# A decoder layer in fp32: the first scratch trip ahead of a weight load, and three reorderings inside the group loop

### What does this kernel compute?

```python
q = (query @ wq).reshape(bs, sq, HQ, DK).transpose(0, 2, 1, 3)
k = (key @ wk).reshape(bs, sk, HKV, DK)
v = (value @ wv).reshape(bs, sk, HKV, DV)
...
q = apply_rope(q, pos)
k = apply_rope(k, curr_seq_pos + jnp.arange(sk))
scores = jnp.einsum('bhqd,bhkd->bhqk', q, k) / scale
...
attn = jax.nn.softmax(scores + m[:, None, :, :], axis=-1)
out = jnp.einsum('bhqk,bhkd->bhqd', attn, v)
out = out.transpose(0, 2, 1, 3).reshape(bs, sq, HQ * DV)
return out @ wo
```

### What does the change do?

In SyncE's program the first trip, `spread(0, 0)`, is issued ahead of the load of the second half of group 1's WQ instead of behind it; in later groups nothing moves there. In VectorE's program of every group from 1 on, `q_cos(g, 2, 1)` and `row_max(g, 1)` stand ahead of `pt_turn(g - 1, 3)`; and in the loop (groups 1 to 6) `accumulate(g - 1, 4)` stands ahead of `row_inverse(g, 1)` and `k_cos(g + 1)`. In ScalarE's program `vw_hi(g, 2, 3)` stands ahead of `pt_hi(g - 1, 3)`. No instruction is added or taken away.

```diff
@@ SyncE, group loop
+                if g == 0:
+                    spread(0, 0)
                 sp.wait_ge(sm["wq_lo"], G * (g + 1) + 2)
                 load_wq(g + 1, 1)
-                spread(g, 0)
+                if g > 0:
+                    spread(g, 0)
                 spread(g, 1)
@@ ScalarE, group loop (and likewise in the last group)
                 q_copy(g, 2, 1)
+                vw_hi(g, 2, 3)
                 pt_hi(g - 1, 3)
                 wq_hi(g + 1, 0)
                 wq_hi(g + 1, 1)
-                vw_hi(g, 2, 3)
                 exps(g, 0)
@@ VectorE, group loop (the first part likewise in the last group)
                 vw_lo(g, 1, 7)
-                pt_turn(g - 1, 3)
                 q_cos(g, 2, 1)
                 row_max(g, 1)
+                pt_turn(g - 1, 3)
                 q_rot(g, 2, 0)
@@ VectorE, group loop
                 row_sum(g, 1)
+                accumulate(g - 1, 4)
+                row_inverse(g, 1)
                 k_cos(g + 1)
-                row_inverse(g, 1)
-                accumulate(g - 1, 4)
                 accumulate(g - 1, 5)
```

More of the change, by code:

```diff
@@ L1193, in _ @@
             q_copy(LAST, 2, 1)
+            vw_hi(LAST, 2, 3)
             pt_hi(LAST - 1, 3)
-            vw_hi(LAST, 2, 3)
             exps(LAST, 0)
@@ L1762, in _ @@
             vw_lo(LAST, 1, 7)
-            pt_turn(LAST - 1, 3)
             q_cos(LAST, 2, 1)
             row_max(LAST, 1)
+            pt_turn(LAST - 1, 3)
             q_rot(LAST, 2, 0)
```

### What did one profiled run look like?

The page is one execution under the profiler, slowest core; times in us unless marked ns, Lnnn a source line. Parts: engine busy times, 40 slices in busy tenths (PEclk is TensorE's granted clock), DMA queues, the critical chain, the costliest instruction groups (busy, mean ns, idle before and its releaser), DMA issues.

```text
span 476.1 us, 10793 instructions
## 1 busy us (share of the span) xinstructions
PE 460.5 (97%) x4056; PEld 378.9 (80%) x4056; DVE 391.3 (82%) x705; ACT 273.2 (57%) x483; POOL 312.8 (66%) x337
## 2 busy tenths in 40 slices
PE   8999999989999999999999999999999999999995
PEld 7877887868878878888888788878877887777874
DVE  2678788698799879988897889888888887998656
ACT  4573647474648364836573666447644743796535
POOL 3387645488658866876787669675966584777604
PEclk9999999989999999999999999999999999999999
DMA  8956200422831383147314731574154112200004
GB/s 266 349 181 120 85 1 1 112 67 73 215 85 49 79 229 68 45 90 219 66 64 95 194 68 65 123 164 98 40 149 110 23 33 58 67 2 1 1 1 176
DMA packets 113077, 46.80 MB, mean 98 GB/s; under 512 B 83097, under 2 KB 101785, under 8 KB 113050
## 3 DMA queue, kind: packets, MB, share of 16 engines
q1 hardware_dynamic: 113050, 46.47, 37.8%
HBM read 36.75 MB, written 9.70 MB: 98 GB/s over the span
## 4 chain that ended last, share of the span: by engine, by line
PE 49%; DVE 11%; POOL 11%; issue 10%; DMA 7%; SPq 6%; ACT 5%; POOLq 0%; ACTq 0%; DVEq 0%
PE bank L352 15%; PE bank L354 14%; PE bank L353 14%; SPq L256 5%; PE bank L460 4%; POOL QS L1899 4%; DMA PB<-probs_save 3%; POOL WQl L1865 3%; DMA probs_save<-SM 2%; ACT VWh L864 2%; PE bank L358 2%; DVE VWl L1265 2%; DVE QR L1409 1%; DMA WQr<-in_L_xattn_wq_dram 1%; DVE SU L1440 1%
## 5 line engine op out<-in xcount | busy, mean ns | idle before, releaser
L1899 POOL TENSOR_TENSOR QS<-QS,SIN 128x512 f32<-128x512 f32 x64 | 83.1, 1298 | 48.9 <-ACT QS L864 47.8
L864 ACT ACTIVATE VWh<-bank 64x512 fp32r<-64x512 f32 x128 | 75.9, 593 | 54.9 <-PE bank L354 53.2
L352 PE MATMUL bank<-XTh,WQh 128*128 128x512 f32 x256 | 100.6, 393 | 2.3 <-DVE VTl L1265 2.3
L354 PE MATMUL bank<-XTh,WQl 128*128 128x512 f32 x256 | 100.2, 392 | 0.0
L353 PE MATMUL bank<-XTl,WQh 128*128 128x512 f32 x256 | 100.2, 391 | 0.0
L1265 DVE TENSOR_TENSOR VWl<-bank,VWh 64x512 fp32r<-64x512 f32 x120 | 82.2, 685 | 16.6 <-ACT VWh L864 14.9
L864 ACT ACTIVATE QS<-bank 128x512 f32<-128x512 f32 x64 | 38.2, 597 | 48.1 <-PE bank L354 47.7
L1911 POOL TENSOR_TENSOR PTl<-SM,PTh 128x512 fp32r<-128x512 f32 x29 | 37.6, 1296 | 35.2 <-ACT PTh L864 35.2
L352 PEld LDWEIGHTS bank<-XTh,WQh 128*128 128x128 f32 x256 | 48.2, 188 | 13.0 <-POOL WQl L1865 2.7
L354 PEld LDWEIGHTS bank<-XTh,WQl 128*128 128x128 f32 x256 | 48.3, 189 | 10.2
L353 PEld LDWEIGHTS bank<-XTl,WQh 128*128 128x128 f32 x256 | 48.4, 189 | 10.0
(11 more groups left out here) (181 smaller groups left out, 976.8 us busy)
## 6 DMA issues: line engine op xcount, KB each, us to landing
WQr<-in_L_xattn_wq_dram SPq DMA_DIRECT2D x16, 512.0 KB, 3.9
WOr<-in_L_xattn_wo_dram SPq DMA_DIRECT2D x8, 1024.0 KB, 6.2
probs_save<-SM SPq DMA_DIRECT2D x29, 256.0 KB, 2.6
PB<-probs_save SPq DMA_DIRECT2D x116, 64.0 KB, 2.7
KVr<-in_L_xattn_wk_dram SPq DMA_DIRECT2D x8, 256.0 KB, 6.3
KVr<-in_L_xattn_wv_dram SPq DMA_DIRECT2D x8, 256.0 KB, 6.8
out_dram<-X SPq DMA_DIRECT2D x8, 256.0 KB, 2.0
X<-in_x_dram SPq DMA_DIRECT2D x3, 512.0 KB, 10.1
```

What stands on the lines that cost most here:

```text
L352: pe.matmul(o, lh, rh, start=start, stop=False)
L354: return pe.matmul(o, ll, rh, start=False, stop=stop)
L864: return act.activation(o, i, ACT.Copy)
L1899: pool.tensor_tensor(q, q, SIN[:, :].unsqueeze(1).broadcast_to([P, 2, S]), ALU.mult)\
```

### How long did it take before?

| what | value |
|---|---|
| time, median of 3 runs | 475.96 us (474.62 to 476.73) |
| the profiled execution | 477.86 us, its span 476.1 us |
| mean granted TensorE clock | 0.996 |
| busy: TensorE matmul, VectorE, GpSimd, ScalarE | 460.5 us (97%), 391.3 (82%), 312.8 (66%), 273.2 (57%) |
| a save to scratch (probs_save from SM), issue to landing | median 2.6 us, 29 times, 256 KB |
| a read back (PB from probs_save), issue to landing | median 2.7 us, 116 times, 64 KB |
| a load of half of WQ, issue to landing | median 3.9 us, 16 times, 512 KB |

### What was predicted before the run?

The prediction took TensorE to bound the kernel. From 476.0 us it subtracted 4.0 for the stall and slow stretch, added 0.5 for the second trip and subtracted 0.5 for the addition: 472.0 us, range 470.2 to 474.4.

### What happened to the run time?

The kernel now needs 1.2% less time.

| | before | after |
|---|---|---|
| time, median of 5 runs each | 475.63 us (474.62 to 476.73) | 470.04 us (469.34 to 470.63) |
| ratio, 95% interval | | 0.9882 (0.9864 to 0.9899) |
| the profiled execution, its span | 477.86 us, 476.1 us | 469.85 us, 468.0 us |
| mean granted TensorE clock | 0.996 | 0.999 |

The kernel became 5.6 us faster by the medians. Lines after the edit in SyncE's program are numbered three higher.

What follows compares the result with a forecast made beforehand.

Steps and rivals of the forecast that it cites:

- 3.5 us on the opening: Stretch up to group 1's first score products: 4.0 us back from the stall and slow stretch, less 0.5 charged.
- 0.5 us on the loop: Groups 1 to 6: the earlier fifth addition returns about half of 0.9 us; the cosine product and maximum return nothing.
- The cosine product and maximum fill a wait for the read-back on an engine with slack: nothing.: VectorE ahead of the fourth turn: moving both operations there only fills a wait, so it was counted as no gain.
- The strongest way that the prediction saw for a slower end: Cosine product waits for its copy, fourth turn slips 1.3 us, reaching TensorE in six groups: 7.8 us; slower had chance 0.05.
- The earlier fifth addition should return about half of the 0.9 us in five waits.: VectorE's addition, moved up in the loop, was to shorten five TensorE waits totalling 0.9 us; 0.5 us was counted.
- 4.0 us back: Opening: issuing the first trip ahead of the weight load removes TensorE's 2.3 us stall and 1.7 us of slow clock.
- 0.5 us charged for the second trip: Second trip gains only about 1 us, so VectorE and TensorE may stand up to 1 us; 0.5 was charged.
- the wait of 2.3 us for the values' low part: TensorE's largest single wait, in group 1; values' low part about 3.7 us earlier was to cover it.
- the 5 that were expected: Weight load slips about 5 us behind the first trip; harmless, as its ScalarE conversion stood behind the first turn anyway.
- The slow clock behind that wait, 1.7 us: Granted clock averaged 0.86 in the wait's 12 us stretch, against 1.00 around it; about 1.7 us was to return.

### Why was the prediction right in its direction and wrong in its terms?

The prediction was 472.0 us with a range down to 470.2; the kernel took 470.04 us, just below the range. The direction was right; the division of the gain was not. It put 3.5 us on the opening (the stretch up to the first score products of group 1, where the first scratch trip is waited for) and 0.5 us on the loop (groups 1 to 6). The main cause of the measured 5.6 us is the loop: with the loop's moves alone, and the first trip left where it was, the kernel took 470.82 us against 475.32, a ratio of 0.9888, where the whole change has 0.9882. That the forecast came within 2 us is luck: the loop gave 4.5 us where it had 0.5, and the first trip moved alone gave 1.5 us where it had 3.5, and the two errors partly cancel.

- **"The cosine product and maximum fill a wait for the read-back on an engine with slack: nothing."** This step failed, and it was the largest of the measured parts. Moved ahead of the turn of a group's fourth block of probabilities (the fourth turn) together with ScalarE's copy of the third value product, and nothing else, they took the kernel from 475.32 to 472.85 us (ratio 0.9946). VectorE had slack over the group, but not at that point: its program stood 0.91 to 1.65 us at the turn for the read-back, and what came behind was late by it. Its low part of the third value product started 10.30 to 11.16 us after the group's first score pair before, and 10.13 us after it with the pair of moves; TensorE's second score pair came 13.55 to 13.61 us behind that low part in each of the six groups of both kernels. So VectorE's delay reached TensorE in full. The profiled loop fell from 145.86 us (144.12 in a second execution of the same loop) to 142.14.
- **The ScalarE half of that move was not weighed at all.** Without it VectorE's reordering makes the kernel slower, 479.84 against 475.61 us, because ScalarE's copy then stands behind the late turn and VectorE waits for the copy: its low part starts 11.26 us after the first score pair in every group. ScalarE's reordering alone gives 475.73, nothing. Only the pair pays. The strongest way that the prediction saw for a slower end was that the cosine product waits for its copy, and that a fourth turn later by 1.3 us reaches TensorE in all six groups, 479.8 us. The cosine product did wait, 0.74 us, and the turn came 0.3 to 1.2 us later after the first score pair (7.73 us instead of 6.56 to 7.42), in the faster kernel as in the slower one; what decided was the copy behind the turn, so that the slower kernel's 479.84 us lies so near is luck.
- **"The earlier fifth addition should return about half of the 0.9 us in five waits."** Under-sized: alone it took the kernel to 474.03 us, 1.3 us by the medians and 1.9 by the ratio of 0.9960. The named waits were taken at their printed length, and they understate the loss: a wait printed as 0.18 us is a distance of 0.58 us between the starts of two matmuls that otherwise follow each other at 0.23 us, so it costs 0.35. The page "Perfetto Trace Analysis" of the Trainium skill, section "Identifying the Most-Contended Engine", says that matmul busy time is a poor measure of headroom because matmuls are pipelined; the trace agrees that they overlap, with 0.39 us printed for a matmul that starts 0.23 us after the one before it.
- **The opening, SyncE's first scratch trip: 4.0 us back, 0.5 us charged for the second trip.** The mechanism was right, the sizes were not. The first save did run alone (2.0 us instead of 4.5), VectorE's first turn came 5.1 us earlier in the profile, and the wait of 2.3 us for the values' low part and the slow stretch behind it went. But the weight load, 3.0 us later instead of the 5 that were expected, now ran beside the second save, which took 4.1 us until its reads were issued; VectorE stood 2.5 us at the second turn, and TensorE waits 1.5 us at the first attention product, where 0.5 was charged. By the profiles the opening fell by 2.0 us (26.21 to 24.23), so without the new wait by an estimated 3.5, and the charge for the second trip is the term that was furthest off here. With the first trip moved alone the kernel took 473.78 us, 1.5 us by the medians; the whole change is 0.8 us below the loop's moves alone, by medians of different runs whose ratios are not told apart by their intervals (0.9882 and 0.9888).
- **The slow clock behind that wait, 1.7 us, was counted as if each execution had it.** The wait stood in the profiles of the six kernels that keep the old first trip, 2.2 to 2.4 us each time. The opening took 26.1 to 26.4 us in four of them and 25.0 and 25.1 in two, and in those two the window from 92 to 104 us shows a granted clock of 1.00 instead of 0.86. So the lower level costs 1.0 to 1.4 us of the opening where it comes, and it does not always come. Of 32 executions of the kernel before taken beside the experiments, 27 have a mean granted clock of 0.993 to 0.997 and a median of 475.6 us, and five have 0.999 or 1.000 and a median of 475.2; where in those executions the clock fell is not known. The page "TensorE: Matmul & The Clock Gate" of the Trainium skill, section "What's actually happening", says that how many matmuls run at the lower level at a kernel's start varies from run to run of one kernel; the runs here agree that one kernel varies, 0.993 to 1.000.

What is not settled: why the read-back that the fourth turn waits for is later in some groups and executions than in others was not taken apart, and no order was tried in which the weight load meets neither save.

### What carries over to other kernels?

On an engine that runs its program in order, a wait is paid by everything behind it: before calling a filled wait worthless because the engine has slack, follow the instructions behind it to the next one that the bottleneck engine waits for. When one engine's instruction is moved behind another, look at what the other engines have queued behind its result, since a reordering can pay only as a pair: 4.2 us slower alone, 2.5 us faster with its partner. A small wait that repeats in every iteration is sized by the distance between the starts of the bottleneck's instructions in that iteration, not by the printed wait (0.4 us a group against 0.2 printed), and it returns only as much as the next limit leaves (0.25 us a group once the larger stall was gone). A transfer that is moved out of one collision is followed to the one that it meets next.

### What did the runs show of the hardware?

- In the kernel before, a save of 256 KB to DRAM landed 2.0 us after its issue where the last 512 KB weight load on the same queue had been issued 3.0 us or more ahead, and after 4.4 to 4.7 us where that load was issued 0.4 to 0.8 us ahead; right behind the four reads of another trip it took 2.4 to 3.6 us. In the kernel after, the second save took 4.0 us with the load issued 3.0 us ahead of it, but itself right behind four reads.
- After nearly the same wait of TensorE (2.2 to 2.4 us) the granted clock of the window from 92 to 104 us was 0.86 in four of six profiled executions and 1.00 in two. At the lower level matmuls of 512 columns started 0.43 us apart in the kernel before, against 0.23 at the full clock.
